# Attention's outputs on 128 partitions with a residual added by TensorE, and paired one-hot matrices built ahead of the row numbers

## The edit

Attention's outputs use all 128 partitions: of the six head pairs, four fill the partitions of one block of 32 columns per tile, and the two left over of both tiles of a group share a third block, so three blocks (`OK`) of 32 columns stand where there were four. The projection of a tile is one matmul over 128 partitions and one over 64 partitions, tiles 0 and 1 of a group on different halves of the array. For tiles 2 and 3 TensorE adds the residual through an identity matmul into the same PSUM bank; VectorE takes the statistics from PSUM, and ScalarE copies the sum to `x1`. In the slots part the eight one-hot matrices of experts 0 and 1 are built right behind `place`, and the ranks and row numbers follow. Counts of keep-warm matmuls change.

```diff
-PAIRS = HALF // PAIR
+PAIRS = P // PAIR
...
-WARM = dict(patches=8, norm=3, scan=2, ssm_norm=10, router=5, probabilities=1, spreading=2, slots=9,
-            attention_outputs=2, attention_norm=9)
+WARM = dict(patches=8, norm=3, scan=2, ssm_norm=10, router=5, probabilities=4, spreading=2, slots=4,
+            attention_norm=9)
...
+        OK = UT + 1
...
-                    nc.scalar.activation(o_half[:, u, i, :], bank[O_BANK[u][i]][0:HALF, 0:P], ACT.Copy,
-                                         scale=bmask[0:HALF, 0:1]).then_inc(o_ready, 1)
+                    nc.scalar.activation(o_half[:, u, i, :], bank[O_BANK[u][i]][:, 0:OK * PAIR], ACT.Copy,
+                                         scale=bmask[:, 0:1]).then_inc(o_ready, 1)
...
             nc.scalar.activation(gap[0:1, 0:1], zeros[0:1, 0:1], ACT.Sigmoid)
+            for t in range(UT, NT):
+                act.wait_ge(x1_acc, t + 1)
+                act.wait_ge(stats_ready, 2 * NT + t + 1)
+                nc.scalar.activation(x1[:, t, :], bank[X1_BANK[t]][:, 0:D], ACT.Copy).then_inc(x1_copied, 1)
...
                     for pair in range(HEADS // 2):
-                        c, g = pair // PAIRS, pair % PAIRS
+                        k, g = (t % UT, pair) if pair < PAIRS else (UT, t % UT * 2 + pair - PAIRS)
...
             def project_attention(u):
                 pe.wait_ge(oT_ready, IP * (u + 1))
                 for t in range(u * UT, (u + 1) * UT):
-                    for k in range(2):
-                        ins = mm(bank[X1_BANK[t]][:, 0:D], oT[:, 2 * t + k, :, :].rearrange("p i n -> p (i n)"), projw[:, k, :],
-                                 start=(k == 0), stop=(k == 1))
-                    ins.then_inc(x1_acc, 1)
+                    mm(bank[X1_BANK[t]][:, 0:D], oT[:, u * OK + t % UT, :, :].rearrange("p i n -> p (i n)"), projw[:, 0, :],
+                       start=(u == 0), stop=False, skip_group_check=True)
+                for t in range(u * UT, (u + 1) * UT):
+                    side = t % UT
+                    r = slice(side * LAST, (side + 1) * LAST)
+                    mm(bank[X1_BANK[t]][:, 0:D], oT[r, u * OK + UT, :, :].rearrange("p i n -> p (i n)"), projw[r, 1, :],
+                       start=False, stop=True, skip_group_check=True, tile_position=(side * LAST, 0)).then_inc(x1_acc, 1)
...
             project_attention(0)
-            keep_warm(bank[3], WARM["attention_outputs"])
+
+            pe.wait_ge(xpb_ready, 1)
+            for t in range(UT, NT):
+                mm(bank[X1_BANK[t]][:, 0:D], ident, xp[:, t, :], start=True, stop=False, skip_group_check=True)
             project_attention(1)
...
-                    V.scalar_tensor_tensor(oT[:, u * 2 * UT:(u + 1) * 2 * UT, i, :],
-                                           bank[O_BANK[u][i]][0:HALF, P:2 * P].rearrange("p (k n) -> p k n", k=2 * UT),
-                                           bmask[0:HALF, 1:2],
-                                           o_half[:, u, i, :].rearrange("p (k n) -> p k n", k=2 * UT), ALU.mult, ALU.add).then_inc(oT_ready, 1)
+                    V.scalar_tensor_tensor(
+                        oT[:, u * OK:(u + 1) * OK, i, :],
+                        bank[O_BANK[u][i]][:, OK * PAIR:2 * OK * PAIR].rearrange("p (k n) -> p k n", k=OK), bmask[:, 1:2],
+                        o_half[:, u, i, :].rearrange("p (k n) -> p k n", k=OK), ALU.mult, ALU.add).then_inc(oT_ready, 1)
...
             def add_attention(t):
                 dve.wait_ge(x1_acc, t + 1)
+                if t >= UT:
+                    return
                 V.tensor_tensor(x1[:, t, :], bank[X1_BANK[t]][:, 0:D], xp[:, t, :], ALU.add).then_inc(x1_ready, 1)
...
-            layer_norm(2, x1, add_attention, affine=(QP_L2W, QP_L2B))
+            layer_norm(2, x1, add_attention, lambda t: bank[X1_BANK[t]][:, 0:D] if t >= UT else None, x1_copied,
+                       (QP_L2W, QP_L2B))
...
-            V.tensor_reduce(rank[:], pos[:], AX_X, ALU.add)
             step(V.tensor_tensor(place[:], pos[:, 0:NT, :], pos[:, NT:J, :], ALU.add))
...
+            for e in range(2):
+                for t in range(NT):
+                    one_hot(e, t)
+            step(V.tensor_reduce(rank[:], pos[:], AX_X, ALU.add))
...
             step(V.scalar_tensor_tensor(rest_row[:], rank[:], float(P + 1), rest_row[:], ALU.is_ge, ALU.mult))
-            one_hot(0, 0)
             step(V.tensor_tensor(first_row[:], first_row[:], rest_row[:], ALU.add))
-            one_hot(0, 1)
             step(V.tensor_tensor(first_row[:], first_row[:], beyond[:], ALU.add))
-            one_hot(0, 2)
             V.tensor_tensor(to_row[:], first_row[:], cst[:, C_DUMP:C_DUMP + J], ALU.min).then_inc(to_row_ready, 1)
-            one_hot(0, 3)
-            for e in range(1, BY_MATMUL):
+            for e in range(2, BY_MATMUL):
                 for t in range(NT):
                     one_hot(e, t)
```

More of the change, by code:

```diff
@@ L201, in vit_block @@
         qkvw = sb("qkvw", [P, 2, 3 * D])
-        projw = sb("projw", [HALF, 2, D])
+        projw = sb("projw", [P, 2, D])
         gatew = sb("gatew", [HALF, 2, E])
@@ L247, in vit_block @@
         prob = xc[:, :, 0:UN]
-        o_half = tokw[0:HALF, :, :].rearrange("p k d -> p (k d)")[:, 0:2 * N].rearrange(
+        OK = UT + 1
+        o_half = tokw[:, :, :].rearrange("p k d -> p (k d)")[:, 0:U * IP * OK * PAIR].rearrange(
             "p (u i n) -> p u i n", u=U, i=IP)
-        oT = xT[:, :, :].rearrange("p c n -> p (c n)").rearrange("p (k i n) -> p k i n", k=2 * NT, i=IP)
+        oT = xT_all[:, :, :].rearrange("p c n -> p (c n)")[:, 0:U * OK * IP * PAIR].rearrange(
+            "p (k i n) -> p k i n", k=U * OK, i=IP)
         top = sb("top", [P, NT, 8])
@@ L337, in vit_block @@
         comb_ready, comb_acc, rest_acc, rest_ready = (sem(n) for n in ("comb_ready", "comb_acc", "rest_acc", "rest_ready"))
-        x1_ready, stats_ready = sem("x1_ready"), sem("stats_ready")
+        x1_ready, x1_copied, stats_ready = sem("x1_ready"), sem("x1_copied"), sem("stats_ready")
         var_ready, rstd_ready = sem("var_ready"), sem("rstd_ready")
@@ L833, in attend @@
                     for pair in range(HEADS // 2):
-                        c, g = pair // PAIRS, pair % PAIRS
+                        k, g = (t % UT, pair) if pair < PAIRS else (UT, t % UT * 2 + pair - PAIRS)
                         for i in range(IP):
                             r = slice(i * PAIR, (i + 1) * PAIR)
-                            ins = mm(bank[O_BANK[u][i]][g * PAIR:(g + 1) * PAIR, 0:2 * P].rearrange(
-                                         "p (h k n) -> p h k n", h=2, k=2 * UT)[:, :, t % UT * 2 + c, :],
+                            ins = mm(bank[O_BANK[u][i]][g * PAIR:(g + 1) * PAIR, 0:2 * OK * PAIR].rearrange(
+                                         "p (h k n) -> p h k n", h=2, k=OK)[:, :, k, :],
                                      v[r, t, pair * PAIR:(pair + 1) * PAIR],
@@ L1060, in statistics @@
                         added(t)
-                        ins = V.bn_stats(st[:, t, :], summed(t) if summed else src[:, t, :])
+                        of = summed(t) if summed else None
+                        ins = V.bn_stats(st[:, t, :], src[:, t, :] if of is None else of)
                         ins.then_inc(stats_ready, 1)
@@ L1077, in normalised @@
                     dve.wait_ge(rstd_ready, U * n + u + 1)
-                    if summed:
+                    if n == 1:
                         dve.wait_ge(copied, (u + 1) * UT)
+                    elif n == 2 and u == 1:
+                        dve.wait_ge(copied, UT)
                     for t in range(u * UT, (u + 1) * UT):
@@ L1434 @@
         "w_out": np.tile(np.repeat(a(L0_attn_W_out)[:S], S, axis=0), (2, 1)),
-        "qkv_w": np.stack([a(L0_ffn_attn_qkv_w)[0:P], np.concatenate([a(L0_ffn_attn_qkv_w)[P:D]] * 2)], axis=1),
-        "proj_w": halves(L0_ffn_attn_proj_w),
+        "qkv_w": by_partition(a(L0_ffn_attn_qkv_w)),
+        "proj_w": by_partition(a(L0_ffn_attn_proj_w)),
         "gate_w": halves(L0_ffn_w_g),
```

## The program it belongs to

```python
h = tok(x); h = h + ssm(_layernorm(h)); x = _layernorm(h)
# attention: 12 heads of 16, causal, within each image of 16 tokens
y = einsum('bhqk,bhkd->bhqd', softmax(scores), v)
x = x + (y.transpose(0, 2, 1, 3).reshape(B, T, C) @ proj_w + proj_b)
# mixture of experts: 8 experts, top 2, capacity 160 rows per expert
xf = layer_norm(x, ln2_w, ln2_b)
exp_rank = cumsum(one_hot(topk_idx))          # a row's slot number in its expert
xb = einsum('nec,nd->ecd', rank one-hot, xf)  # gather rows into slots
out = gelu(xb @ fc_w + fc_b) @ pj_w + pj_b
x = x + einsum('nec,ecd->nd', weights, out);  h = h + x
```

## The kernel as it stood

| What | before |
|---|---|
| median of 3 executions | 127.38 us |
| profiled execution: its own time, span | 126.78 us, 125.0 us |
| TensorE granted clock over the span | 1.0 of full speed |
| PE busy | 116.0 us (93%), 1286 instructions |
| DVE busy | 62.4 us (50%) |
| ACT busy | 41.4 us (33%) |
| POOL busy | 26.1 us (21%) |
| chain that ended last, by engine | PE 73%, DVE 18%, ACT 3%, issue 2%, POOL 1% |

### One profiled run, no edit

One profiled execution on the slowest core, in us unless ns is written; L12 is line 12 of the kernel. 1 busy time (PEld: TensorE's weight loads), 2 busy tenths in 40 slices (PEclk: granted clock), 3 DMA queues, 4 the chain that ended last, 5 costly groups with the idle time before them and its releaser, 6 DMA issues.

```text
span 125.0 us, 3112 instructions
## 1 busy us (share of the span) xinstructions
PE 116.0 (93%) x1286; PEld 92.4 (74%) x1291; DVE 62.4 (50%) x210; ACT 41.4 (33%) x105; POOL 26.1 (21%) x31
## 2 busy tenths in 40 slices
PE   6999589999999999588989999999999999999990
PEld 2799358656465787368446899989988898989780
DVE  2002947986863286849888710514701450461391
ACT  0040114763337922357035006413055005532000
POOL 0000220000399300000400777300062450030000
PEclk9999999999999999999999999999999999999999
DMA  3999889999960000007499999267001100007103
GB/s 82 311 353 324 263 266 350 393 422 482 424 225 3 5 5 5 0 5 252 100 383 423 416 394 356 104 169 136 5 31 63 39 31 31 0 31 197 60 0 126
DMA packets 11839, 22.71 MB, mean 182 GB/s; under 512 B 3089, under 2 KB 7874, under 8 KB 11794
## 3 DMA queue, kind: packets, MB, share of 16 engines
q1 hardware_dynamic: 9376, 19.40, 43.8%
q0 software_dynamic: 720, 1.75, 3.9%
q10 hardware_dynamic: 1730, 1.37, 3.8%
HBM read 19.58 MB, written 4.26 MB: 191 GB/s over the span
## 4 chain that ended last, share of the span: by engine, by line
PE 73%; DVE 18%; ACT 3%; issue 2%; POOL 1%; DVEq 0%
PE bank L982 13%; PE bank L962 8%; PE bank L600 6%; PE bank L633 5%; PE bank L967 5%; DVE conv L1125 4%; PE bank L987 3%; DVE st L1061 3%; PE bank L776 3%; PE bank L940 3%; PE bank L993 3%; PE bank L655 2%; PE bank L910 2%; PE bank L895 2%; DVE xT L1189 2%
## 5 line engine op out<-in xcount | busy, mean ns | idle before, releaser
L584 ACT ACTIVATE hid<-bank,ppt 128x160 f32<-128x160 f32 x48 | 14.4, 407 | 31.5 <-PE bank L967 22.9
L982 PE MATMUL bank<-pjw,hid 128*128 128x192 f32 x96 | 17.1, 329 | 0.0
L982 PEld LDWEIGHTS bank<-pjw,hid 128*128 128x128 f32 x96 | 15.4, 190 | 0.5 <-issue 0.5
L600 PE MATMUL bank<-zeros 128*128 128x512 bf16 x49 | 13.9, 420 | 1.5 <-DVE zeros L1101 1.2
L415 POOL TENSOR_TENSOR rstd<-ve,cst 128x2 f32<-128x2 f32 x6 | 4.4, 734 | 50.3 <-DVE ve L1074 33.2
L1314 DVE TENSOR_TENSOR conv<-bank,pjb 128x192 f32<-128x192 f32 x10 | 3.6, 357 | 19.1 <-PE bank L982 17.5
L450 POOL DMA_INDIRECT choice_out<-conv,put x7 | 6.7, 958 | 24.8 <-DVE conv L1314 12.6
L600 PEld LDWEIGHTS bank<-zeros 128*128 128x128 bf16 x54 | 5.2, 104 | 6.8 <-issue 2.1
L442 POOL DMA_INDIRECT slot_rows<-tokw,to_row x8 | 8.0, 998 | 9.3 <-DVE to_row L1261 7.2
L962 PE MATMUL bank<-ssm,fcw 128*128 128x160 f32 x60 | 9.2, 303 | 0.0
L962 PEld LDWEIGHTS bank<-ssm,fcw 128*128 128x128 f32 x60 | 8.4, 190 | 0.3 <-issue 0.3
(11 more groups left out here) (166 smaller groups left out, 192.2 us busy)
## 6 DMA issues: line engine op xcount, KB each, us to landing
fcw<-in_fc_w SPq DMA_DIRECT2D x8, 768.0 KB, 9.6
pjw<-in_pj_w SPq DMA_DIRECT2D x8, 576.0 KB, 10.7
pat<-in_patches SPq DMA_DIRECT2D x6, 256.0 KB, 4.7
slot_rows<-in_empty SPq DMA_DIRECT2D x1, 1300.0 KB, 16.4
pat<-slot_rows SPq DMA_DIRECT2D x7, 130.0 KB, 2.5
choice_out<-zeros SPq DMA_DIRECT2D x1, 768.0 KB, 17.6
pjb<-in_pj_b SPq DMA_DIRECT2D x1, 768.0 KB, 3.9
pat<-choice_out SPq DMA_DIRECT2D x4, 192.0 KB, 3.9
```

The source lines that it names most:

```text
L584: nc.scalar.activation(hid[:, e % HB, f, :], bank[2 * (e % 2) + m][:, n * CAP:(n + 1) * CAP], ACT.Gelu, bias=ppt[:, PP_FCB + e * KF + f:PP ...
L600: mm(to[:], zeros_b[:, 0:P], zeros_b[:], start=True, stop=True)
L982: ins = mm(to[:, 0:D], hid[:, first_e % HB, f, 0:P], pjw[:, first_e, f, :], start=(f == 0), stop=(f == KF - 1))
```

## Timing with the edit

Run time went down by 0.55%.

The kernel takes 126.0 us (median of 18 executions) against 126.78 us for the kernel before (median of 18 as well). The ratio is 0.9945, 95% interval 0.992 to 0.9971: 0.7 us faster, with an interval of about 0.4 to 1.0 us.

A forecast was written before the change was run, and what follows sets the result against it. The path was taken to be VectorE's up to 61.2 us and TensorE's from 66.05 us. Attention's 1.0 us and dispatch's 0.4 us make 1.4 us reaching the end: 125.9 us, range 124.7 to 127.2 us.

The forecast's parts named there:

- Attention: Merges through additions and statistics on VectorE's path: shorter merges and additions moved off VectorE sum to 1.0 us saved.
- The merges of even and odd heads: Eight VectorE merges after attention: 0.235 us each instead of 0.27 us, 0.3 us less with ScalarE's first eviction.
- The additions that leave VectorE: Token tiles 2 and 3: two additions of 0.27 us leave, 0.54 us; statistics back to back give about 0.2 us more.
- VectorE goes from the merges straight on to its additions: Attention's end: TensorE's identity matmuls and ScalarE's copies fall in time in which both wait for VectorE.
- Dispatch: Up to the first experts' hidden layer: TensorE resumes at about 71.1 us instead of 71.50 us, 0.4 us, not 1.1 us.
- VectorE's affine sets the start of the hidden layer: Dispatch: the hidden layer waits for this affine, still preceded by expert 2's one-hots and the row numbers.
- Its place: The affine's start relative to the cumulative count: about 0.15 us later, the rank's reduction being a step of its own.
- gapless: TensorE behind the hidden layer's start runs without gaps, so 1.4 us should reach the end.
- slots just in time: Row numbers about 0.3 us later; slots' reads come at 83.9 us, TensorE wants them at 84.5 us.
- The rival named as strongest: Later row numbers delay scattered rows 2 to 3 us, TensorE waits at slots' transposes: 128.5 us; no separate chance given.
- The terms behind the attention: Dispatch saves 0.4 us; behind it TensorE is gapless, with the slots' reads just in time.

## Looking back

### Why the prediction was right in direction and range, and twice too large in its gain

The prediction gave 125.9 us, 1.4 us less; measured were 126.0 us and a ratio of 0.9945 (0.992 to 0.9971), 0.7 us less. That the stated level lies so much closer than the stated gain is luck: it was counted from 127.38 us, a median of only three executions, and the kernel before has 126.78 us over 18.

The main cause of the 0.7 us, by the traces: the pair's hidden layer starts 0.61 us sooner after the cumulative count, since its one-hot matrices are built first and five keep-warm matmuls are gone, and the attention's stretch is 0.22 us shorter; 0.33 us of that is lost again in a wait for the slots' rows. That is 0.50 us. The remaining 0.2 us is within the interval, and within what the stretches outside the changed part scatter by between traces (0.5 us); it is not explained.

**Attention, forecast 1.0 us, measured 0.22 us. This is the term that failed.** Its parts:
- The merges of even and odd heads were to save 0.3 us; they take 1.97 us instead of 2.15 us, 0.18 us less.
- The additions that leave VectorE were to save 0.74 us. With them put back on VectorE and all else as changed, the stretch was 0.63 us longer and the ratio to the kernel before was 1.0029, so this part was nearly right.
- The step that failed was that VectorE goes from the merges straight on to its additions, with TensorE's work in time in which it waits anyway. A wait for the first projected sum stood at nothing, and it is 0.64 us, where before the addition followed the merges by 0.05 us: 0.18 and 0.63 us gained, 0.59 us lost. TensorE waits only until the first merges are done, at 56.22 us, and from there runs without a break past the second group's sums at about 59.7 us. With the residual back on VectorE the wait was still 0.64 us, so it is the projection's and not the identity matmuls', for whose sums VectorE did not wait. That kernel was 0.41 us slower in this stretch than the one before: using all 128 partitions, in this order of matmuls, loses time.

Why the first sum is late, though the projection of two tiles takes 1.45 us instead of 1.57 us: VectorE's first addition begins 1.55 us after TensorE's first projection matmul, and before 1.03 us. The larger part is the order, both tiles' 128-row matmuls ahead of both 64-row ones. With each tile finished before the next (and the residual on VectorE) it was 1.21 us, 0.34 us less. The other 0.18 us fits the step from 128-row to 64-row matmuls, an attribution that no run isolates: each such step in the projection, either way, leaves the weight loads idle for 0.22 to 0.23 us, four times in the changed kernel from the first 64-row matmul to the keep-warm matmuls, while between the 96-row matmuls of the kernel before and its keep-warm matmuls there is no break of that size. The Trainium skill, TensorEngine Tiling (Array Packing), Key Properties, says that changing the tiling mode, not just the tile, drains TensorE; the traces agree in that each such change has its idle time, 0.22 to 0.23 us of weight loads here. Finishing one tile before the next makes a change at every matmul; the first addition began 0.31 us behind the merges instead of 0.64 us, but VectorE then waited 0.22 and 0.19 us for the second tiles, and the stretch grew by another 0.28 us.

**Dispatch, forecast 0.4 us, measured 0.61 us.** That VectorE's affine sets the start of the hidden layer was right: it begins at 69.94 us and the hidden layer at 70.43 us, about 0.1 us after the last dispatch matmul. Its place was wrong by 0.3 us: forecast 0.15 us later after the count than before, it came 0.14 us sooner, 4.13 us instead of 4.27 us. The forecast carried over a cost that only the old order has, in which the first one-hot matrices stand between the row-number steps and the others behind them. There the last of twelve one-hot matrices, 0.74 us into GpSimd's first scatter, took 0.56 us instead of 0.30 us and held up the affine behind it by 0.27 us. With the new order the row numbers and the scatter come later and the one-hot matrices are done by then. Less 0.27 us and plus the forecast's own 0.15 us is 0.12 us sooner. All three kernels with the old order show the long one, none of the five with the new order does; that the scatter causes it was not tested by itself. With the old order and the five keep-warm matmuls still gone, TensorE waited 0.58 us for the first one-hot matrix and the hidden layer came 5.23 us after the count, as before. The new order with all nine keep-warm matmuls was not run; an estimate from the 5.52 us that lay between their start and the hidden layer before puts the hidden layer at 71.05 us, 5.24 us after the count against 5.23 us before, so that neither alone would gain.

**Behind it, "gapless", and slots just in time: missed by 0.33 us.** The reads were forecast to be issued at about 81.4 us and came at 82.32 us. About half of that is that row numbers were ready at 69.18 us, not at about 68.7 us, as the attention gave less; the rest is a collision that was not foreseen. GpSimd's last scatter of rows takes 1.54 us instead of 0.96 us, because it now runs while VectorE adds x1 into h2 (0.95 us, two operands in SBUF, 768 elements a partition). Before, that addition started after the last scatter had ended. With the addition moved behind the first expert output, 1.3 us later, and nothing else changed, the scatter took 0.96 us again, the reads went out 0.40 us sooner after the hidden layer's start, the wait was gone and the ratio to the kernel before was 0.9915. The Trainium skill, SBUF — State Buffer, Who interferes with whom, says that a VectorE instruction with two SBUF inputs contends with a GpSimd instruction that reads SBUF. The traces fit it, four kernels with the overlap showing 1.54 to 1.56 us and the four without 0.96 us; that the scatter is held up as a reader of SBUF, where its row numbers lie, is not shown. How wide TensorE's wait gets is uncertain: it was 0.33 us in the changed kernel, 0.52 us and 0.76 us in two others with the same order, and nil in one whose second read landed 2.15 us after its issue instead of 2.44 us.

The rival named as strongest, TensorE waiting 2 to 3 us at the slots, was the right place and a tenth of the size. The terms behind the attention missed in opposite directions, 0.2 us too little and 0.33 us too much, which hides part of the error in the sum.

### What to carry to other kernels

When one engine's share of a stretch is made shorter, find out when its next input from the other engine comes: here the first sum came later, and most of what the merges and the moved additions had saved went into the wait for it. Price a new order of matmuls by the time to the first result that somebody waits for, with its changes of tiling, and not by the total. When a forecast takes an instruction's time from the kernel before, look for one that is longer than its like and for what ran beside it. When an engine gets ahead, list what it now runs beside: a VectorE addition of two SBUF tensors slid over a GpSimd scatter on the path and cost a third of a microsecond that moving one line gave back.

### What the runs showed of the hardware that I had not expected

- A step between 128-row and 64-row fp32 matmuls leaves the weight loads idle: 0.22 to 0.23 us in every trace with the new projection (192 columns), and 0.17 us at the steps in the experts' hidden layers (160 columns), in the kernel before too. Steps between 128-row keep-warm and 96-row matmuls show no such break.
- A one-hot matrix by VectorE (128x160) takes 0.56 us instead of 0.30 us when it begins 0.74 us into GpSimd's first indirect scatter, in each of the three kernels with the old order.
- An indirect scatter by GpSimd is held from 0.96 us to 1.54 to 1.56 us by a VectorE addition of two SBUF tensors that started about 0.25 us before it.
- The four stretches between the first merge and the third expert output (the attention's end, the router, the dispatch, the first experts) repeat to 0.02 us between traces where their code is the same and no read is waited for, while the first 55 us and the last 37 us scatter by about half a microsecond each. In the last one the cause is visible: VectorE waited 2.07 us for a read of expert outputs in the changed kernel, and in the kernel with the old order only 1.07 us, after which TensorE and no longer this read set the final additions.
